# Row DMAs addressed by byte offsets, sixteen to a register load, in a graph network kernel

**Profiler page.** The page is one execution under the profiler, slowest core; times in us unless marked ns, Lnnn a source line. Parts: engine busy times, 40 slices in busy tenths (PEclk is TensorE's granted clock), DMA queues, the critical chain, the costliest instruction groups (busy, mean ns, idle before and its releaser), DMA issues.

```text
span 5874.0 us, 108259 instructions
## 1 busy us (share of the span) xinstructions
PE 3301.3 (56%) x17082; PEld 2856.3 (49%) x17082; DVE 2936.5 (50%) x7981; ACT 881.9 (15%) x2352; POOL 4378.2 (75%) x4593
## 2 busy tenths in 40 slices
PE   7788888888888534444444444443444433444343
PEld 5666667666666534434344443433343433434333
DVE  5555555555555444445444444544444445544444
ACT  2333333333333100000000000010000000000000
POOL 7777777777777577777777777767777777777775
PEclk9788777887777666666666666666666666666666
DMA  2222222222322222222222222222222222222222
GB/s 74 65 65 66 65 66 65 66 65 66 72 65 66 56 49 54 54 54 54 54 56 57 54 54 54 54 54 44 54 56 58 54 54 53 54 56 54 54 54 54
DMA packets 315227, 340.99 MB, mean 58 GB/s; under 512 B 215882, under 2 KB 218287, under 8 KB 314431
## 3 DMA queue, kind: packets, MB, share of 16 engines
q0 software_dynamic: 146720, 225.66, 18.3%
q1 hardware_dynamic: 156064, 106.31, 6.3%
q10 hardware_dynamic: 11648, 2.26, 0.2%
HBM read 288.28 MB, written 45.56 MB: 57 GB/s over the span
## 4 chain that ended last, share of the span: by engine, by line
POOL 73%; issue 24%; PE 2%; DVE 1%; DMA 0%; ACT 0%; POOLq 0%; SPq 0%; DVEq 0%; ACTq 0%
POOL b_ring L1163 73%; PE b_ps L1209 1%; PE b_ps L1190 0%; DVE b_ring L1600 0%; PE b_ps L1183 0%; PE b_ps L1244 0%; PE b_ps L1232 0%; DMA b_ring<-x_rows,b_src_idx 0%; DMA b_agg<-b_agg_tab 0%; DMA b_ring<-b_m_tab,b_src_idx 0%; PE b_ps L1222 0%; DMA b_m_tab<-b_m_sb 0%; DVE b_bn L1517 0%; PE b_ps L1240 0%; PE b_ps L1227 0%
## 5 line engine op out<-in xcount | busy, mean ns | idle before, releaser
L1163 POOL DMA_INDIRECT b_ring<-b_m_tab,b_src_idx x3048 | 2889.6, 948 | 990.0 <-issue 929.1
L1600 DVE SCALAR_TENSOR_TENSOR b_ring<-b_ring,b_keep_b 128x96 f32<-128x96 f32 x4353 | 1395.0, 320 | 1093.6 <-DMA b_ring<-b_m_tab,b_src_idx 869.5
L1163 POOL DMA_INDIRECT b_ring<-x_rows,b_src_idx x1537 | 1487.6, 968 | 470.2 <-issue 468.3
L1209 PE MATMUL b_ps<-b_ring,b_hot 128*128 128x96 f32 x9378 | 1786.2, 378 | 55.6 <-DVE b_rows_out L1500 51.8
L1209 PEld LDWEIGHTS b_ps<-b_ring,b_hot 128*128 128x128 f32 x9378 | 1751.5, 292 | 89.0 <-DVE b_rows_out L1500 82.3
L1222 PE MATMUL b_ps<-b_held_in,b_hot_head 128*128 128x96 f32 x672 | 205.2, 399 | 1198.3 <-ACT b_held_in L1383 1184.5
L1277 PE MATMUL b_ps<-b_ident,b_ring 128*96 128x128 f32 x336 | 138.3, 412 | 1158.6 <-DVE b_ring L1600 1158.4
L1222 PEld LDWEIGHTS b_ps<-b_held_in,b_hot_head 128*128 128x128 f32 x672 | 136.2, 253 | 1271.6 <-ACT b_held_in L1383 1269.9
L1475 DVE TENSOR_TENSOR b_hot<-b_ps,b_end_rel 128x1792 f32<-128x1792 f32 x336 | 679.0, 2021 | 0.0
L1277 PEld LDWEIGHTS b_ps<-b_ident,b_ring 128*96 128x96 f32 x336 | 62.8, 187 | 1194.3 <-DVE b_ring L1600 1169.0
L1190 PEld LDWEIGHTS b_ps<-b_w2a_sb,b_hT 97*128 97x128 f32 x3126 | 508.7, 238 | 205.5 <-ACT b_hT L1363 102.7
(11 more groups left out here) (82 smaller groups left out, 1661.9 us busy)
## 6 DMA issues: line engine op xcount, KB each, us to landing
b_ring<-b_m_tab ACTq DMA_DIRECT2D x4992, 0.4 KB
b_ring<-b_m_tab SPq DMA_DIRECT2D x4992, 0.4 KB
b_ring<-b_m_tab,b_src_idx POOLq DMA_INDIRECT x3048, 2.5
b_ring<-x_rows SPq DMA_DIRECT2D x2496, 0.4 KB
b_ring<-x_rows,b_src_idx POOLq DMA_INDIRECT x1537, 2.5
b_agg_tab<-b_rows_out SPq DMA_DIRECT2D x336, 48.0 KB
b_ea_sb<-b_ea SPq DMA_DIRECT2D x112, 136.0 KB
b_ring<-x_rows ACTq DMA_DIRECT2D x832, 0.4 KB
```

Source lines behind the costliest of these rows:

```text
L1163: pool.indirect_dma_start(ring[:, s, g, :], None, table, bass.IndirectOffsetOnAxis(src_idx[:, b * BG + g:b * BG + g + 1], 0)).then_inc(gat ...
L1209: mm = nc.tensor.matmul(ps_agg[:, 0:D], hot[:, q, g, :], ring[:, s, g, :], start=g == 0, stop=g == b_steps(b) - 1)
L1600: v.scalar_tensor_tensor(ring[:, s, g, :], ring[:, s, g - 1, :], keep_b[:, q, g:g + 1], ring[:, s, g, :], ALU.mult, merge).then_inc(step_d ...
```

**Old kernel.**

| | before |
|---|---|
| median of 3 runs | 5877.51 us (5873.99 to 5878.01) |
| profiled execution | 5875.8 us, span 5874.0 us |
| GpSimd busy | 4378.2 us, 75% of the span, 4593 instructions |
| TensorE matmul busy | 3301.3 us, 56% |
| VectorE busy | 2936.5 us, 50% |
| ScalarE busy | 881.9 us, 15% |
| chain that ended last, by engine | POOL 73%, issue 24%, PE 2%, DVE 1% |
| row DMAs of SyncE | 2496 from `x_rows`, 4992 from `m_tab` |
| row DMAs of ScalarE | 832 from `x_rows`, 4992 from `m_tab` |

**Reference program.**

```python
# pass 0: messages are products, summed by destination
h = relu(edge_attr @ W1.T + b1); w = h @ W2.T + b2
agg = segment_sum(w * x[src], dst)
x = layernorm(x + relu(x @ Ws.T + bs + agg @ Wn.T + bn))
# passes 1 and 2: messages are rows of a table, their maximum is taken
def sage(x): 
    m = relu(x @ Wp + bp)
    return x @ Ws + segment_max(m[src], dst) @ Wn + b
h = l2norm(relu(sage1(x)))
x = layernorm(x + l2norm(sage2(h)))
```

**Modification.** A column is cut into 8 pieces of 16 rows. Pass 0 gets three such columns per turn (batches 7, 9, 11) and passes 1 and 2 four (7, 9, 11, 13). VectorE multiplies the table of indices by 384 once, and SyncE and ScalarE load sixteen byte offsets at a time; the DMAs address the table and the tile as bytes. The table of indices now lies on 8 partitions. In pass 0 SyncE takes 6, 5 and 5 pieces of the three columns and ScalarE 2, 3 and 3; in the other passes each takes four of every column.

```diff
-PIECE = 8
-ROW_BATCHES = [7, 9, 11]
-ROW_TARGETS = [[7, 11], [7, 9, 11], [7, 9, 11]]
-ROW_PARTS = [[(0, 96), (96, P)], [(0, 64), (64, P)], [(0, 64), (64, P)]]
-ROW_COLS = [len(t) for t in ROW_TARGETS]
+PIECE = 16
+PIECES = P // PIECE
+ROW_BATCHES = [7, 9, 11, 13]
+ROW_COLS = [3, 4, 4]
+ROW_SHARES = [[(6, 2), (5, 3), (5, 3)], [(4, 4)] * 4, [(4, 4)] * 4]
+ROW_BYTES = D * 4
...
 def row_pieces(ph, e, k):
-    lo, hi = ROW_PARTS[ph][e]
-    per = (hi - lo) // PIECE
-    total = per * ROW_COLS[ph]
-    assert total % K == 0
-    each = total // K
-    return [(i // per, lo + (i % per) * PIECE) for i in range(k * each, (k + 1) * each)]
+    todo = []
+    for c, (n_sp, n_act) in enumerate(ROW_SHARES[ph]):
+        assert n_sp + n_act == PIECES
+        todo += [(c, i) for i in (range(n_sp) if e == 0 else range(n_sp, PIECES))]
+    assert len(todo) % K == 0
+    each = len(todo) // K
+    return todo[k * each:(k + 1) * each]
...
-    row_idx = sb("row_idx", [1, (BT - 1) * MAX_COLS * P], I32)
+    row_idx = sb("row_idx", [PIECES, (BT - 1) * MAX_COLS * PIECE], I32)
+    row_off = sb("row_off", [PIECES, (BT - 1) * MAX_COLS * PIECE], I32)
...
     def gather_rows(eng, engine, ph, e, J, k):
-        table = x_rows if ph == 0 else m_tab[ph - 1]
-        for c, p0 in row_pieces(ph, e, k):
-            at = J * (MAX_COLS * P) + (ROW_BATCHES.index(row_target(ph, c)) * P + p0)
-            _, rows = nc.values_load_multi_w_load_instructions(
-                row_idx[0:1, bass.ds(at, PIECE)], engines=[engine],
-                min_val=0, max_val=N - 1,
-                skip_runtime_bounds_check_because="an index of a node, as the other gathers of the same array take it")
-            for i, row in enumerate(rows):
-                eng.dma_start(ring[p0 + i:p0 + i + 1, row_slot(ph, c), ROW_STEP, :], table[bass.ds(row, 1), :]
+        table = (x_rows if ph == 0 else m_tab[ph - 1]).rearrange("n d -> (n d)").unsqueeze(0).bitcast(U8)
+        for c, i in row_pieces(ph, e, k):
+            _, offsets = nc.values_load_multi_w_load_instructions(
+                row_off[i:i + 1, bass.ds(J * (MAX_COLS * PIECE) + c * PIECE, PIECE)], engines=[engine],
+                min_val=0, max_val=(N - 1) * ROW_BYTES,
+                skip_runtime_bounds_check_because="the byte offset of a node's row; the other gathers take the same indices")
+            for n, offset in enumerate(offsets):
+                p = i * PIECE + n
+                eng.dma_start(ring[p:p + 1, row_slot(ph, c), ROW_STEP, :].bitcast(U8), table[:, bass.ds(offset, ROW_BYTES)]
                               ).then_inc(rows_gathered[ph][c], 16)
...
+        dve.wait_ge(row_idx_loaded, 16)
+        v.tensor_scalar(row_off[:, :], row_idx[:, :], float(ROW_BYTES), None, ALU.mult).then_inc(row_off_ready, 1)
```

More of the change, by code:

```diff
@@ L13 @@
 I32 = mybir.dt.int32
+U8 = mybir.dt.uint8
 P = 128
@@ L809 @@
 AGG_ROWS = NP + P
-PIECE = 8
-ROW_BATCHES = [7, 9, 11]
-ROW_TARGETS = [[7, 11], [7, 9, 11], [7, 9, 11]]
-ROW_PARTS = [[(0, 96), (96, P)], [(0, 64), (64, P)], [(0, 64), (64, P)]]
-ROW_COLS = [len(t) for t in ROW_TARGETS]
+PIECE = 16
[3 more added lines that the diff above has]
+ROW_SHARES = [[(6, 2), (5, 3), (5, 3)], [(4, 4)] * 4, [(4, 4)] * 4]
 ROW_STEP = BG - 1
+ROW_BYTES = D * 4
 MAX_COLS = len(ROW_BATCHES)
 def row_target(ph, c):
-    return ROW_TARGETS[ph][c]
+    return ROW_BATCHES[c]
 def row_column(ph, b):
@@ L838, in row_pieces @@
 def row_pieces(ph, e, k):
-    lo, hi = ROW_PARTS[ph][e]
-    per = (hi - lo) // PIECE
-    total = per * ROW_COLS[ph]
-    assert total % K == 0
-    each = total // K
-    return [(i // per, lo + (i % per) * PIECE) for i in range(k * each, (k + 1) * each)]
+    todo = []
[5 more added lines that the diff above has]
+    return todo[k * each:(k + 1) * each]
+for _ph in range(3):
+    for _c in range(ROW_COLS[_ph]):
+        _at = [_k for _e in range(2) for _k in range(K) for _x in row_pieces(_ph, _e, _k) if _x[0] == _c]
+        assert max(_at) < row_target(_ph, _c) <= min(_at) + SLOTS - 1
 def b_steps(b):
@@ L978, in build_by_batch @@
     gathered = [[sem(f"b_gathered{s}_{h}") for h in range(2)] for s in range(SLOTS)]
-    row_idx_loaded = sem("b_row_idx_loaded")
+    row_idx_loaded, row_off_ready = sem("b_row_idx_loaded"), sem("b_row_off_ready")
     rows_gathered = [[sem(f"b_rows_gathered{ph}_{c}") for c in range(ROW_COLS[ph])] for ph in range(3)]
@@ L1059, in sync_program @@
         sp.wait_ge(zeros_stored, 48)
-        sp.wait_ge(row_idx_loaded, 16)
+        sp.wait_ge(row_off_ready, 1)
         for ph in range(3):
@@ L1410, in body @@
                         if ph == 0:
-                            act.wait_ge(row_idx_loaded, 16)
+                            act.wait_ge(row_off_ready, 1)
                         else:
@@ L1747 @@
     cols = b_src.reshape(P, BNB, BG)[:, :, ROW_STEP].T
+    cols = np.concatenate([cols, np.zeros((K, P), i32)])
     row_src = np.stack([[cols[J * K + t] for t in ROW_BATCHES] for J in range(BT - 1)])
+    row_src = row_src.reshape(BT - 1, MAX_COLS, PIECES, PIECE).transpose(2, 0, 1, 3)
     arrays = {"src": src, "dst": dst, "ea": ea, "x_pm": x_pm, "xT": rows(x, TURNS * CS * P).T, "w1z": w1z,
               "b1": a["L0_gnn_b1"][:, None], "w2a": w2a, "wsa": wsa, "wn": wn, "wpsa": wpsa, "x_rows": x,
-              "b_first": b_dst[None, ::BE], "b_src": b_src, "b_row_src": row_src.reshape(1, -1), "b_dst": by_batch(b_dst),
+              "b_first": b_dst[None, ::BE], "b_src": b_src, "b_row_src": row_src.reshape(PIECES, -1), "b_dst": by_batch(b_dst),
               "b_nxt": by_batch(shifted(b_dst, 1, -1, NP)), "b_prv": by_batch(shifted(b_dst, -1, -1, NP)), "b_ea": b_ea}
```

**After the run.** Change in run time: +4.9%.

| | before | after |
|---|---|---|
| median, runs of this comparison | 5877.76 us (5873.99 to 5882.77) | 6168.31 us (6158.41 to 6171.58) |
| ratio | | 1.0492, 95% interval 1.0480 to 1.0504 |
| span of the profiled execution | 5874.0 us | 6169.8 us |
| first gather of the second pass | 1996.17 us | 2251.55 us |
| first gather of the third pass | 3933.13 us | 4240.04 us |

The changed kernel is 4.9% slower. By the starts of the passes, the first took 255.4 us longer, the second 1988.5 in place of 1937.0 us (51.5 longer), and the third 1929.8 in place of 1940.9 us (11.1 shorter). The sum is the difference of the spans, 295.8 us. So the loss lies in the first pass, and a smaller one in the second.

What follows compares the result with a forecast made beforehand. GpSimd was taken to bound the kernel, its chain 73% gathers and 24% issue gaps. Removing 39 gathers saves 13 x 1.27 + 26 x 1.25 = 49 us, so 5877.5 - 49 = 5828.5 us; predicted 5829 us, range 5818 to 5858 us.

Steps and rivals of the forecast that it cites:

- GpSimd bounds the kernel, and 39 gathers at 1.25 to 1.27 us are 49 us off its path: GpSimd, all three passes: 13 gathers fewer in each, all on the path, 13 x 1.27 + 26 x 1.25 = 49 us saved.
- The price: GpSimd: one gather with its issue gap takes 1.25 us on the message tables and 1.27 us on the features.
- The addressing makes a row cheaper, so that 32 rows take about 11 us, no more than 24 did: ScalarE's row DMAs: byte offsets drop the multiply, perhaps the MOVE; 32 rows with two loads take 11 us, 24 took 11.15.
- the pitch: ScalarE: time from one row DMA to the next, 0.40 us before, estimated at 0.25 to 0.32 us with byte offsets.
- Whether it holds depends on what the helpers can issue while GpSimd does a batch in 17 us: SyncE and ScalarE: going from 24 to 32 rows per batch, they must keep up with GpSimd's batch of about 17 us.
- a parenthesis: First pass: the forecast's only mention of ScalarE's rows there, going from 8 to 16 per batch.
- The strongest way to slower: ScalarE: pitch stays 0.40 us, load of sixteen doubles, slack overrun by 8 us in 26 turns, about 6037 us; slower 0.10.

**Why the prediction was wrong.**

The measured outcome is 6168.3 us against 5877.8 us, 4.9% slower; forecast was 5829 us, with a 10% chance of slower. The main cause is ScalarE's block of row DMAs in the first pass, which the change took from 8 rows to 16 per batch, from 3.8 to 6.5 us. With no rows on ScalarE in that pass, and all else of the change but its third column there, the kernel took 5904.6 us. In the kernel before, with its own addressing, moving eight rows per batch of that pass from SyncE to ScalarE took it to 6459.5 us (one execution). With activations of the same 6.5 us in place of the rows it took 6172.5 us (one execution), so ScalarE's time is enough to explain the loss, and no cost of the DMAs is needed.

- *GpSimd bounds the kernel, and 39 gathers at 1.25 to 1.27 us are 49 us off its path.* The price holds: 949 and 970 ns per gather, before and after. But it is a saving only while GpSimd is the bound, and in the first pass it no longer was: of the 207.6 us that it waited for free slots nearly all lay there, and at the end of that pass it waited 111.5 us, where it had been 32.9. Only the third pass gave something back, 11.1 of its 13 x 1.25 = 16 us.
- *The addressing makes a row cheaper, so that 32 rows take about 11 us, no more than 24 did.* The mechanism was right, a size was off. The multiply left the row, the MOVE stayed, and the pitch fell from 0.40 to 0.34 us, not to 0.30; the register load of sixteen takes 1.23 us, where the load of eight took 0.74. 32 rows took 11.85 us, against 11.15 us for 24, and the load before them half a microsecond more. The addressing alone, with the columns and shares of the kernel before, took 5875.8 us, 1.0001 of before (0.9992 to 1.0011).
- *Whether it holds depends on what the helpers can issue while GpSimd does a batch in 17 us.* This is the step that failed. It set ScalarE's rows against a batch of GpSimd, as if ScalarE had the rest of it free, and passed over the first pass in a parenthesis. There the rows are in series with TensorE. TensorE can't start the next batch's network until ScalarE has copied the handed-on rows, and ScalarE comes to that copy after its rows, then has to serve the network before it comes to the next. Over all batches from 100 to 1900 us this loop took 20.2 us in the mean, where GpSimd needs 17.3; before the change it took 17.5 us, as much as GpSimd.
- *Nothing was said of TensorE's clock.* The longer block leaves TensorE idle for 3.2 us per batch before the product that needs the copy, where it was 1.4 us, and its mean granted clock in the first pass fell from 0.79 to 0.68. By the two levels of the clock, 0.5 and 1.0, the share of time at 1.2 GHz went from (1 - 0.79) / 0.5 = 42% to (1 - 0.68) / 0.5 = 64%. The network's 68x512 products, which take 594 ns at full clock and 1061 at half, went from 717 to 894 ns in the mean, so from 26% of them at half clock to 64%. In the changed kernel 44 of 89 waits for the copy were longer than 2.5 us, and the network behind all 44 ended at half clock. That this is part of the cause, and no bystander, two runs show in which ScalarE's rows were as in the changed kernel: with 9 of 14 products of one stage left out, TensorE idled 4.7 us, all of the network ran at half clock (1062 ns) and the second pass began 192 us later; with 24 products added, it idled 0.2 us, the clock was 0.91 and the second pass began 91 us earlier. The page "TensorE: Matmul & The Clock Gate" of the Trainium skill, section "HAM oscillation — how this bites in real kernels", describes matmuls that start cold again after each wait for a DMA. The trace agrees for those 44 waits, with ScalarE's copy in the place of the DMA; behind the 45 shorter ones the network ended at half clock 22 times.
- *The strongest way to slower was ScalarE overrunning its slack in the second and third passes, for 6037 us.* Its engine was right and its place was not. In the second pass ScalarE did fall behind, but only 51.5 us came of it: with that pass at three columns and 16 rows per batch on ScalarE, the kernel took 6118.1 us, and the wait of GpSimd at the end of the pass went from 89.7 to 27.5 us. The third pass, which has no products for a next table on ScalarE, kept up and got shorter.

The warning was in the trace of before: TensorE was busy 1498.6 of 1800 us in the first pass, 83%, against 541.2 of 1200 us in the second, 45% (busy us, counts, granted clock, DMA share, GB/s):

```profile
2600.00:3800.00 1200.00, 541.22 (x2758) 494.57 (x2758) 563.80 (x1482) 85.09 (x327) 907.87 (x958) 0.62 0.24 55
```

And at full clock ScalarE's copy already came 3.8 us after its last copy of weights, right behind its load and 8 rows, with TensorE idle 0.9 us for it. So the first pass was the one with the least slack.

The loss comes about in both ways. In batches without node update or table load the loop took 2.6 us more at full clock (11.2 to 13.8) and 1.1 us more at half (18.4 to 19.5), and more of them ran at half (23 of 66, then 34 of 56). Its 13.8 us at full clock are still under GpSimd's 17.3. What is not settled is how the 255 us split between the issue time and the clock, since a longer block makes the longer wait that the half clock follows. The 24 added products brought back 91 us, but ran on 1.5 us past the copy they were to fill the wait for.

**What to carry to other kernels.**

Before work goes to an engine that looks idle (ScalarE was 15% busy), look for what stands behind it in that engine's order, and who waits for that: an issue block is in series with the next instruction, and "share of the time free" says nothing of it. Check each stage by itself, the one with the shortest slack first. When a loop goes through TensorE, take the stretches at either level of its clock, for a wait put into such a loop may also be paid at 1.2 GHz in what follows.

**What the runs showed of the hardware that was not expected.**

- TensorE's granted clock went down when work was taken from it and up when work was added: 0.68 in the changed kernel's first pass, 0.59 with 9 of 14 products of a stage left out (where the products' own time, 1062 ns in the mean, is that of half clock throughout), 0.91 with 24 products put into its idle time. I had expected the reverse, a clock held down by load.
- TensorE's idle time in all does not tell the clock. With no rows on ScalarE in the first pass it was idle 340 of 1800 us, with a granted clock of 0.80; in the changed kernel 306 us, with 0.68. In the first none of the 103 waits for the copy was longer than 2.5 us, in the second 44 of 89 were.
- The response to ScalarE's block is steep. From 4.9 to 6.1 us it cost 78 us over the pass, and from 6.1 to 6.5 us another 122 us, which is 1.1 us per batch for 0.4 us of block. Each of these is one execution.
- A register load of eight values took 0.74 us and one of sixteen 1.23 us, 0.09 and 0.08 us per row. So a load twice as long saves little. The page "DMA: Bandwidth & Descriptors" of the Trainium skill, section "Issuing engines are not separate DMA queues", says that the sequencer's time to start a DMA is usually small relative to the DMA. In this kernel that time, 0.34 us for each row of 384 bytes and 5.3 us per batch, made up the block that the first pass paid for, with the 1.23 us of the load.
